# Attention layers of a vision tower: patch queries of both images on 128 partitions, class queries in rows of their own, q and k projected by halves of the heads

**Profile.** One profiled execution on the slowest core, in us unless ns is written; L12 is line 12 of the kernel. 1 busy time (PEld: TensorE's weight loads), 2 busy tenths in 40 slices (PEclk: granted clock), 3 DMA queues, 4 the chain that ended last, 5 costly groups with the idle time before them and its releaser, 6 DMA issues.

```text
span 292.4 us, 7072 instructions; the slowest of 8 cores (287.6 to 292.4 us)
## 1 busy us (share of the span) xinstructions
PE 271.6 (93%) x2598; PEld 235.3 (80%) x2598; DVE 115.6 (40%) x301; ACT 99.7 (34%) x303; POOL 62.3 (21%) x82
## 2 busy tenths in 40 slices
PE   7899998999798999999799989899998978999996
PEld 7788984988498999988499849899998835898674
DVE  2336368335844212214823494521221275152421
ACT  2234138322834232402732364323231503303450
POOL 7101125021510322201511151032224020000020
PEclk9999999899999999999979999999999995558999
DMA  6999989897516299894507550529200000000000
GB/s 132 286 261 245 286 287 305 270 243 209 197 11 235 69 236 278 224 298 168 186 6 242 179 200 30 165 44 300 90 3 2 0 0 2 2 2 0 1 2 16
DMA packets 26033, 41.77 MB, mean 143 GB/s; under 512 B 11848, under 2 KB 18184, under 8 KB 26000
## 3 DMA queue, kind: packets, MB, share of 16 engines
q1 hardware_dynamic: 25856, 41.13, 47.6%
q10 hardware_dynamic: 144, 0.20, 0.2%
HBM read 41.22 MB, written 0.10 MB: 141 GB/s over the span
## 4 chain that ended last, share of the span: by engine, by line
PE 78%; DVE 10%; issue 5%; DMA 3%; ACT 2%; POOL 1%; SPq 0%; DVEq 0%; ACTq 0%; POOLq 0%
PE bank L1179 76%; DMA ring<-in_weights 3%; DVE kz L997 2%; DVE big L946 2%; ACT big L706 1%; PE bank L1382 1%; DVE sm L962 1%; DVE big L1004 1%; DVE bias L1110 1%; DVE v L1021 1%; POOL big L551 1%; DVE mx L953 1%; DVE sm L963 0%; ACT big L701 0%; PE bank L1606 0%
## 5 line engine op out<-in xcount | busy, mean ns | idle before, releaser
L1179 PE MATMUL bank<-big,ring 128*128 128x130 f32 (+1 forms) x640 | 67.8, 280 | 0.4 <-issue 0.2
L1179 PEld LDWEIGHTS bank<-big,ring 128*128 128x128 f32 (+1 forms) x640 | 60.4, 170 | 6.3 <-issue 4.1
L1179 PE MATMUL bank<-xn,ring 128*128 128x130 f32 (+1 forms) x384 | 35.2, 278 | 0.0
L1179 PEld LDWEIGHTS bank<-xn,ring 128*128 128x128 f32 (+1 forms) x384 | 33.4, 189 | 1.0
L576 POOL TENSOR_TENSOR big<-big 128x390 f32<-128x390 f32 x16 | 17.6, 1118 | 60.8 <-ACT big L767 31.8
L1179 PE MATMUL bank<-ug,ring 128*128 128x130 f32 (+1 forms) x288 | 28.7, 282 | 0.5 <-DVE ug L939 0.5
L1071 DVE TENSOR_TENSOR big<-big 128x390 f32<-128x390 f32 x16 | 12.1, 768 | 42.5 <-ACT big L767 35.7
L1179 PEld LDWEIGHTS bank<-ug,ring 128*128 128x128 f32 (+1 forms) x288 | 25.7, 189 | 2.5 <-issue 1.5
L767 ACT ACTIVATE big<-bank 128x390 f32<-128x390 f32 x32 | 13.7, 502 | 36.6 <-PE bank L1179 36.6
L1179 PE MATMUL bank<-big,v 128*128 128x130 f32 (+2 forms) x192 | 21.0, 342 | 1.4 <-DVE big L1004 1.4
L1179 PEld LDWEIGHTS bank<-big,v 128*128 128x128 f32 (+2 forms) x192 | 17.9, 197 | 2.1 <-issue 1.8
(11 more groups left out here) (190 smaller groups left out, 351.3 us busy)
## 6 DMA issues: line engine op xcount, KB each, us to landing
ring<-in_weights SPq DMA_DIRECT2D x55, 576.0 KB, 6.3
ring<-in_weights SPq DMA_DIRECT2D x16, 384.0 KB, 6.6
ring<-in_weights SPq DMA_DIRECT2D x1, 480.0 KB, 7.7
ring<-in_weights SPq DMA_DIRECT2D x1, 292.0 KB, 3.0
big<-in_patches SPq DMA_DIRECT2D x1, 192.0 KB, 3.6
big<-in_patches ACTq DMA_DIRECT2D x1, 192.0 KB, 3.8
ring<-in_weights SPq DMA_DIRECT2D x4, 48.0 KB, 6.1
ring<-in_weights SPq DMA_DIRECT2D x3, 64.0 KB, 6.1
```

Source lines behind the costliest of these rows:

```text
L1179: return pe.matmul(dst, lhs, rhs, start=start, stop=stop)
```

**Starting point.**

| | before |
|---|---|
| time, median of 3 | 294.32 us (294.19 to 294.47) |
| span of the profiled execution, slowest core (core 6) | 292.4 us |
| spans of the 8 cores | 287.6 to 292.4 us |
| PE busy | 271.6 us (93%) |
| PE weight loads busy | 235.3 us (80%) |
| DVE, ACT, POOL busy | 115.6, 99.7, 62.3 us (40, 34, 21%) |
| chain of waits, by engine | PE 78%, DVE 10%, issue 5%, DMA 3%, ACT 2%, POOL 1% |
| granted TensorE clock, mean of core 6 | 0.947 |

**Reference program.**

```python
def _L0_ffn_ref(x, ...):                       # x: [16, 65, 192]
    b, s, d = x.shape                          # H, DK = 12, 64
    bias = relative_position_bias(rel_emb, s)  # [1, 12, 65, 65]
    h = x
    for i in range(4):
        nx = t5_layer_norm(h, ln1[i])          # w * x * rsqrt(mean(x*x) + eps)
        q = (nx @ attn_q[i]).reshape(b, s, H, DK)
        k = (nx @ attn_k[i]).reshape(b, s, H, DK)
        v = (nx @ attn_v[i]).reshape(b, s, H, DK)
        scores = jnp.einsum('bqhd,bkhd->bhqk', q, k) + bias
        attn = jax.nn.softmax(scores, axis=-1)
        ctx = jnp.einsum('bhqk,bkhd->bqhd', attn, v).reshape(b, s, H * DK)
        h = h + ctx @ attn_o[i]
        nx = t5_layer_norm(h, ln2[i])
        ...                                    # relu ffn; layers 1 and 3 add 8 experts, top 2
```

**Patch.** Scores, softmax and probabilities go from four units of 65 partitions to two halves of the heads on 128 partitions: 64 patch queries of image 0 and 64 of image 1. The two class queries go apart: POOL spreads them into `class_q`, two images x 12 heads come out in rows of their own (`class_P`), and they have a bias of their own, filled once by four small DMAs. The score and context matmuls become matmuls of 64 x 64 corners of the array; k is no longer padded with zeros. q and k are projected for the first half of the heads, their scores are computed, and then the rest of the projection follows; for the second chunk of features the q and k weights of one half share a slot, so their loads have three parts. `rcol` is turned out of `rstd` by six matmuls of one column, and the matmuls that gave it from the squares, and the square roots for it, are gone. The exponentials take one instruction per half and one for the class rows. Some of the evictions move between DVE, ACT and POOL. The bias on 128 partitions needs more matmuls and copies ahead of the layers.

```diff
-PARTS = {"a_qv": 3, "a_o": 5, "b_sc": 3, "b_o": 3}
+PARTS = {"a_qv": 3, "a_o": 5, "b_sc": 3, "b_o": 3} | {f"{_m}{_l}": 3 for _m in "qk" for _l in range(LAYERS)}
...
-        rcol = sb("rcol", [N, IMAGES])
-        bias = sb("bias", [N, HEADS, N])
...
+        rcol = sb("rcol", [128, 4])
+        bias = sb("bias", [128, 2, 2, FH, N])
+        class_bias = sb("class_bias", [128, N])
+        class_P = sb("class_P", [128, N])
+        class_mx = sb("class_mx", [128, 1])
+        class_sm = sb("class_sm", [128, 1])
+        class_q = sb("class_q", [128, IMAGES, FC * 32])
+        in_half = sb("in_half", [128, 2])
+        bias_row = sb("bias_row", [1, HEADS, N])
         qT = sb("qT", [128, FC, T])
         kz = sb("kz", [128, FC, IMAGES, 2 * N])
         v = sb("v", [128, IMAGES, F])
         big = sb("big", [128, 9408])
-        mx = sb("mx", [N, IMAGES, HEADS])
-        sm = sb("sm", [N, IMAGES, HEADS])
+        mx = sb("mx", [128, 2, HB])
+        sm = sb("sm", [128, 2, HB])
...
-        P = part(N, 2, IMAGES, HB * N)
-        PT = part(128, 2, IMAGES, HB * N)
+        P = part(128, 2, HB * N)
+        PT = part(128, FC, 2, IMAGES, N)
...
+        kT = kz.rearrange("p j i n -> p (j i n)")[:, 0:FC * T].rearrange("p (j t) -> p j t", j=FC)
...
+        def turned(h, r):
+            return (PT[0:N, h * FH:(h + 1) * FH, r, :, 1:],
+                    bank[0:N, 2 * h + r, 0:FH * 128].rearrange("p (j i q) -> p j i q", j=FH, i=IMAGES))
...
+                if name[:-1] in ("q", "k") and name[0] == name[:-1]:
+                    l, half = name[-1], "qk".index(name[0])
+                    wq, wk = (a["weights"][ENTRY[m + l]] for m in "qk")
+                    own, rows = slice(half * D1, (half + 1) * D1), slice(D1 * (1 - half), D1 * (2 - half))
+                    other = wq if half else wk
+                    return [(slot[own, :], w[own, :]), (slot[rows, 0:F], w[rows, 0:F]), (slot[rows, F:], other[own, F:])]
...
+                    wait(pool, l_rs, 1, 1)
+                    wait(pool, l_xc, 1, 2)
+                    pool.tensor_tensor(uT[:, :, :], xc[:, :, :], over(ln_rstd[:, :], 2), ALU.mult).then_inc(l_done.sem, 1)
...
+                def class_queries(h):
+                    wait(pool, q_ev, layer, h + 1)
+                    for r in range(2):
+                        at = h * FH * 32 + r
+                        pool.tensor_scalar(class_q[:, :, at:at + 2 * 34 + 1:34], qT[:, h * FH:(h + 1) * FH, 0:T:N].rearrange("p j i -> p i j"),
+                                           in_half[:, r:r + 1], None, ALU.mult).then_inc(q_class.sem, 1)
+                def by_head(h, x, op):
+                    p = P[:, h, :].rearrange("p (h k) -> p h k", h=HB)
+                    return pool.tensor_tensor(p, p, x[:, h, :].unsqueeze(2).broadcast_to([128, HB, N]), op)
+                class_queries(0)
+                class_queries(1)
+                for h in range(2):
+                    wait(pool, p_max, layer, (1, 2)[h])
+                    by_head(h, mx, ALU.add).then_inc(p_sub.sem, 1)
+                for h in range(2):
+                    wait(pool, p_inv, layer, (1, 3)[h])
+                    by_head(h, sm, ALU.mult).then_inc(p_nrm.sem, 1)
...
+            def bias_columns(s, half):
                 k0, k1 = BSPLIT[s] * BK, min(N, BSPLIT[s + 1] * BK)
...
+                return (bias[:, half, :, :, k0:k1],
+                        bank[:, s, 0:(k1 - k0) * HEADS].rearrange("p (k h j r) -> p h r j k", h=2, j=FH, r=2)[:, half])
+            act.wait_ge(t_bias, 1)
+            for half in range(2):
+                act.activation(*bias_columns(0, half), ACT.Copy).then_inc(t_bev, 1)
...
                 inverse_root(rstd[:, :], bank[:, 6 if which else 7, 0:T], eps6, n_rs)
...
+                act.activation(bias_row[:, :, k0:k1], bank[0:1, (2, 5)[s], 0:(k1 - k0) * HEADS].rearrange("p (k h) -> p h k", h=HEADS),
+                               ACT.Copy).then_inc(t_brow, 1)
...
+            act.wait_ge(t_brow, 2)
+            act.wait_ge(c_mem, 7)
+            for i in range(IMAGES):
+                for half in range(2):
+                    at = i * D1 + half * HP
+                    act.dma_start(class_bias[at:at + HB, :], bias_row[:, half * HB:(half + 1) * HB, :]).then_inc(s_cb, 16)
             ln_block(1)
...
+                def queries(h):
                     wait(act, q_full, layer, h + 1)
-                    act.activation(qT[:, h * FH:(h + 1) * FH, :], chunks(bank[:, h], FH), ACT.Copy).then_inc(q_ev.sem, 1)
-                for u in range(4):
-                    exp(layer, u)
+                    act.activation(qT[:, h * FH:(h + 1) * FH, :], chunks(bank[:, 2 * h + 1], FH), ACT.Copy).then_inc(q_ev.sem, 1)
+                def exp(h):
+                    wait(act, p_sub, layer, h + 1)
+                    act.activation(P[:, h, :], P[:, h, :], ACT.Exp).then_inc(p_exp.sem, 1)
                 def values(h, i):
                     wait(act, v_full, layer, 2 * i + h + 1)
                     act.activation(v[0:N, i, h * HB * DK:(h + 1) * HB * DK], bank[0:N, VBANK[h][i], 0:HB * DK], ACT.Copy,
-                                   scale=rcol[:, i:i + 1]).then_inc(v_act.sem, 1)
+                                   scale=rcol[0:N, 1 + i:2 + i]).then_inc(v_act.sem, 1)
+                def transposed(h):
+                    wait(act, pt_full, layer, h + 1)
+                    act.activation(*turned(h, 1), ACT.Copy).then_inc(pt_act.sem, 1)
+                queries(0)
                 wait(act, n_rc, layer, 1)
+                act.activation(rcol[:, :], bank[:, 5, 0:4], ACT.Copy).then_inc(n_rc.sem, 1)
+                queries(1)
+                wait(act, n_rc, layer, 2)
+                exp(0)
+                values(0, 0)
+                wait(act, p_max, layer, 3)
+                act.activation(class_P[:, :], class_P[:, :], ACT.Exp, bias=class_mx[:, :],
+                               accum_out=class_sm[:, :]).then_inc(p_exp.sem, 1)
+                exp(1)
                 values(0, 1)
                 values(1, 0)
...
+                transposed(0)
+                wait(act, c_full, layer, 1)
+                act.activation(cT[:, 0:FH, :], chunks(bank[:, 4], FH), ACT.Copy).then_inc(c_ev.sem, 1)
+                transposed(1)
...
+            dve.wait_ge(t_bias, 2)
+            for half in range(2):
+                k0, k1 = BSPLIT[1] * BK, N
+                dve.tensor_copy(bias[:, half, :, :, k0:k1],
+                                bank[:, 1, 0:(k1 - k0) * HEADS].rearrange("p (k h j r) -> p h r j k", h=2, j=FH, r=2)[:, half]
+                                ).then_inc(t_bev, 1)
...
+            dve.wait_ge(s_cb, 64)
...
+                def keys(h):
                     wait(dve, k_full, layer, h + 1)
...
+                    dve.tensor_tensor(kT[:, h * FH:(h + 1) * FH, :], chunks(bank[:, 2 * h], FH), over(rstd[:, :], FH),
+                                      ALU.mult).then_inc(k_ev.sem, 1)
+                def biased(h):
+                    wait(dve, s_full, layer, h + 1)
+                    dve.scalar_tensor_tensor(P[:, h, :].rearrange("p (r x) -> p r x", r=2), bank[:, 2 * h:2 * h + 2, 0:FH * N],
+                                             rcol[:, 0:1], bias[:, h].rearrange("p r j k -> p r (j k)"),
+                                             ALU.mult, ALU.add).then_inc(p_add.sem, 1)
+                def largest(h, n):
+                    wait(dve, p_add, layer, n)
+                    dve.tensor_reduce(mx[:, h, :], P[:, h, :].rearrange("p (h k) -> p h k", h=HB), AX.X, ALU.max,
+                                      negate=True).then_inc(p_max.sem, 1)
+                def inverse(h, n):
+                    wait(dve, p_exp, layer, n)
+                    step(dve.reduce_sum(sm[:, h, :], P[:, h, :].rearrange("p (h k) -> p h k", h=HB), AX.X))
+                    dve.reciprocal(sm[:, h, :], sm[:, h, :]).then_inc(p_inv.sem, 1)
+                def transposed(h):
+                    wait(dve, pt_full, layer, h + 1)
+                    if not h:
+                        for i in range(IMAGES):
+                            at = 3 * 128 + i * D1
+                            src = bank[0:N, 0, at:at + D1].rearrange("p (h x) -> p h x", h=2)[:, :, 0:HB]
+                            dst = PT[0:N, :, :, i, 0].rearrange("p (h j) r -> p h (j r)", h=2)
+                            dve.tensor_copy(dst, src).then_inc(pt_dve.sem, 1)
+                    dve.tensor_copy(*turned(h, 0)).then_inc(pt_dve.sem, 1)
+                keys(0)
+                wait(dve, n_rc, layer, 2)
+                biased(0)
+                keys(1)
+                largest(0, 1)
+                biased(1)
+                largest(1, 2)
+                dve.scalar_tensor_tensor(class_P[:, :], bank[:, 2, FH * N:FH * N + N], rcol[:, 3:4], class_bias[:, :],
+                                         ALU.mult, ALU.add).then_inc(p_add.sem, 1)
+                wait(dve, p_add, layer, 3)
```

(187 more changed lines are left out.)

119 lines of the change are left out of this document (21 added, 98 removed).

**Outcome.** The edit cost 2.9% of the run time.

The changed kernel is slower: ratio 1.0286, 95% interval 1.0237 to 1.0335, which with 294.4 us before is 302.8 us. I had forecast 289.3 us.

A forecast was written before the change was run, and what follows sets the result against it. It took each layer's middle stretch to be held by four units' softmax passing through DVE, ACT and POOL. Saving 6.5 us in four layers, less about 1.5 us of setup, gave 5 us less: 289.3 us, range 283 to 296.

The forecast's parts named there:

- One layer ends some 1.6 us earlier.: Attention layer, walked through by durations: the output projection ends some 1.6 us earlier, 6.5 us in four layers.
- the halved passes: Softmax in each layer's middle stretch: four units become two, halving elementwise passes, so DVE loses about 4 us per layer.
- little earlier: Start of each layer's scores: PE must project the second half first, so the pipeline starts little earlier than now.
- The class rows and copies give back about half of 4 us.: DVE in each layer: class rows, small copies and longer waits between two units return about half of 4 us saved.
- The same pass time on 128 partitions.: Softmax passes: 0.62 us on DVE and 0.83 us on POOL, the same on 128 partitions as on 65.
- PE comes out nearly even: Score and context matmuls: more but smaller; PE saves or loses about 1 us per layer, depending on overlap of corners.
- The first branch: Score and context matmuls: if corners of the array overlap in pairs, PE saves about 1 us per layer.
- Layer 0's clock of 0.75 may stay as it is.: Layer 0 behind the softmax: two long exchanges instead of four short ones may leave the clock at 0.75.
- About 1.5 us of setup.: Ahead of the layers: the wider bias, the class rows and their DMAs cost about 1.5 us.
- The rival.: Attention layers: non-overlapping small matmuls and exposed POOL, DVE, class chain cost 0.5 to 1 us each; 297 us; slower 0.22.

**Why the prediction was wrong.**

The prediction was 289.3 us, 5 us faster; the change made the kernel 8.5 us slower (302.8 for 294.3 us).

**The main cause.** The layers gained nothing at full clock, and PE's waits cost the slowest core twice, as waits and as lost clock; the lost clock is the largest part. (1) The class rows' bias comes by four small DMAs that ACT issues at 32 us, and the first k eviction waits for them; on the slowest core that is 1.1 us, up to 2.5 us on others, on top of a start of the layers 1.1 us later. (2) In each layer PE has gaps of 0.81, 1.22 (in layer 1 1.57) and 1.05 us (in layer 3 1.2) close together ahead of the contexts (before: 0.3, 0.7 to 1.06 and 0.3 us, in layer 1 0.6, 0.8 and 0.3). Among or behind them the granted clock falls to half in 12 of 32 cases (8 cores, 4 layers), and the stretch from the first context matmul to the end of the layer takes up to 9.25 us, not 6.57. On the slowest core the layers took 91.2 us: 82.4 at full clock, 1.1 of DMA wait and 7.7 us of lost clock, where the slowest core before lost 3.2 us (85.4 in all). 4.5 us of clock, 1.1 of DMA, 1.1 of later start and 0.2 at full clock, with some 0.5 us elsewhere, are the 7.4 us between the spans of 292.4 and 299.8 us. Filling the gaps with matmuls whose result nobody reads brought the changed kernel from 1.028 to 1.007 of the time before. Since the kernel before also gains by filling (0.990), about half of that 2% is loss that the change added. The rest, 1.7% between the two filled kernels, is mostly layer 0: on the slowest core of the filled one the wait for the DMAs cost 1.8 us and the clock lost behind it 2.8 us; with the DMAs issued early both were gone on all 8 cores.

This is the account of the slowest core, which sets the time. The average core lost no more clock in the layers than before, 3.3 us in both kernels. The falls are about as many (16, four of them in layer 0's middle stretch, against 17), but one costs up to 2.7 us and not 1.6, and four of them met on the slowest core, where before no core had more than three. The mean span grew by 4.8 us all the same: 1.1 of later start, 1.3 of DMA wait, 0.2 else in the layers, and 2.1 us behind the layers (110.1 for 108.0 us). That last stretch took 105.8 to 110.8 us by core in either kernel, with a part of 10 to 24 us at half clock late in it, and 108.8 us in the mean when the changed kernel was profiled again; that its 2.1 us belong to the change is not shown, and on the slowest cores it took 110.7 and 110.2 us.

The PE timelines show the clock by the matmuls' durations. "TensorE: Matmul & The Clock Gate" of the Trainium skill, in its section "Why this matters for your kernels", warns of idle gaps between bursts of matmuls; the traces here agree in kind only: the clock fell behind gaps of 0.3 to 1.6 us that come in a row, shorter ones than the section names.

**"One layer ends some 1.6 us earlier."** This is the step that failed first: 6.5 us in four layers were forecast, and at full clock they take 82.4 us for 82.2, a layer 20.3 to 20.8 us in both kernels. The forecast had the gain come from the halved passes. They took nothing off the middle, from the first score to the first context matmul: it takes 10.0 to 10.4 instead of 8.65 to 9.0 us, and without the class rows still 8.74 (9.1 in layer 1). As the timelines read, the first contexts wait for one unit's passes in turn, and each pass takes as long as before (0.62 us for the biased scores, 0.84 for 0.83 on POOL). What was gained lies elsewhere: the first scores come 1.0 us earlier after the norm's moments, where the forecast had "little earlier" (0.94 us of the projection now stands behind them), and the end is 0.27 us shorter.

**"The class rows and copies give back about half of 4 us."** As busy time the term was somewhat too large, and it was wrong in place. DVE's busy time in a layer fell by 3.4 us and not by 2, of which the class rows had given back 1.4 (8.82 us with them, 7.42 without). But they lie on the chain: without class rows the middle took 8.74 us, so they cost 1.27 us per layer, 5.1 us in four. In the filled kernel leaving them out took the time from 1.007 to 0.986 of before, on another chip. They stand in DVE's queue between the second half's maximum and the last copy; layer 1, core 2 (start, us):
```profile
79.01 0.56 DVE L1034 TENSOR_REDUCE mx<-big 128x6 f32<-128x390 f32 x1
79.49 0.28 DVE L1059 SCALAR_TENSOR_TENSOR class_P<-bank,rcol,class_bias 128x65 f32<-128x65 f32 x1
79.87 0.22 DVE L1062 TENSOR_REDUCE class_mx<-class_P 128x1 f32<-128x65 f32 x1
80.01 0.55 DVE L1039 TENSOR_REDUCE sm<-big 128x6 f32<-128x390 f32 x1
80.66 0.19 DVE L1040 RECIPROCAL sm<-sm 128x6 f32<-128x6 f32 x1
80.77 0.16 DVE L1065 RECIPROCAL class_sm<-class_sm 128x1 f32<-128x1 f32 x1
81.03 0.85 DVE L1067 TENSOR_SCALAR class_P<-class_P,class_sm 128x65 f32<-128x65 f32 x1
81.80 0.54 DVE L1039 TENSOR_REDUCE sm<-big 128x6 f32<-128x390 f32 x1
82.45 0.19 DVE L1040 RECIPROCAL sm<-sm 128x6 f32<-128x6 f32 x1
82.91 0.61 DVE L1070 TENSOR_SCALAR v<-bank,rcol 65x384 f32<-65x384 f32 x1 [0.27 <-issue]
83.45 0.24 DVE L1049 COPY big<-bank 65x12 f32<-65x12 f32 x2
83.60 0.54 DVE L1050 COPY big<-bank 65x384 f32<-65x384 f32 x1
```
PE's first transposes ended at 82.93 us, and the copy that the contexts wait for began at 83.60: it stands behind the second half's sum, an eviction of v and the class copies. Without the class rows, and at full clock, the layer takes 19.1 to 19.5 us, 1.2 to 1.6 us less than before. That is near the forecast's 1.6 us by luck: it comes from the earlier scores and the shorter end, and the forecast had the class rows in.

**"The same pass time on 128 partitions."** Right: biased scores 0.62 us on 128 as on 65 partitions, POOL 0.84 for 0.83.

**"PE comes out nearly even", 1 us less if corners overlap in pairs and 1 us more if not.** The first branch held, and more. Layer 1 at full clock, before (core 6), then changed (core 6; us, busy of PE, PEld, DVE, ACT, POOL, granted clock, DMA share, GB/s):
```profile
65.52:86.31 20.79, 19.05 (x161) 15.15 (x161) 12.32 (x28) 9.93 (x40) 6.09 (x8) 1.00 0.48 148
66.35:87.21 20.86, 17.32 (x226) 12.64 (x226) 8.91 (x22) 6.44 (x15) 5.74 (x10) 1.00 0.47 145
```
PE is busy 1.7 us less. 24 instructions of 64 x 64 corners took 0.58 us together, so both halves' scores with the class ones took 1.7 us (0.58, 0.55, 0.58) instead of 2.85. "TensorEngine Tiling (Array Packing)" of the Trainium skill says under Key Properties that tiles operate independently; the 0.58 us agree. PE work saved became PE idle time, since the waits for DVE and POOL set the end of the middle stretch.

**"Layer 0's clock of 0.75 may stay as it is."** This took one row as a property of layer 0. In the traces of the kernel before the clock falls in any layer (in layers 0 to 3 on 3, 6, 7 and 1 of the cores), and in the changed kernel, with its longer gaps, a fall costs up to 2.7 us, not 1.4 to 1.6. On the slowest core this step is 4.5 of the 7.4 us.

**"About 1.5 us of setup."** The start came 1.1 us later, but the wait for the DMAs behind it, 1.1 to 2.5 us on six of the eight cores, was not in the sum, nor the clock lost behind it.

**The rival.** The forecast for the slower side, 297 us, said that small matmuls would not overlap and that the chain of DVE, POOL and class rows would be exposed. Its second half held in part (the class rows cost 1.27 us per layer), its first did not, and it had no clock in it.

**What to carry to other kernels.**

Before counting saved passes, ask where PE will wait: fewer and larger units in a softmax chain took 3.4 us per layer off DVE's busy time here and, class rows apart, left the time to the first contexts as it was, while PE's gaps grew from 1.3 to 1.7 us per layer to 3.1 to 3.4. A few gaps close together can cost the clock of what follows, and the slowest of eight cores is the one on which such losses meet, so read all eight and their mean. Compare layers at full clock and at fallen clock apart; a few matmuls to nowhere, where the trace shows a gap, both test the cause and pay here. Rows that are few (class queries) cost a pass each on the chain, and a small DMA behind a full weight stream must be issued well ahead of its use.

**What the runs showed of the hardware beyond this.**

Four DMAs of 1.5 KB each were slow while the weights streamed (242 GB/s from 32.0 to 41.3 us): on the slowest core ACT spent 3.4 us on issuing them, the last from 34.9 us on, and the eviction that waited for them began at 41.2 us. Issued early by POOL they took 4.2 to 6.6 us to land (median of the four, by core).

A level of the clock between the two, 0.81, held for 155 to 160 us on four to six cores in the profiled executions of the three changed kernels without the DMA wait (DMAs early, DMAs early and filled, no class rows). In the runs' mean clocks it shows as pairs: cores 0 and 1, 2 and 3, 4 and 5, or 6 and 7 are down together at 0.86 to 0.88, one to three pairs in each of the 15 runs of these kernels. The filled kernel had it in none of 8 runs, the kernel before filled in none of 10, the changed kernel in 2 of 8, and the kernel before, which has no such wait either, in 3 of 24. "TensorE: Matmul & The Clock Gate" of the Trainium skill describes, in its section "Seeing it yourself", a peak-current limiter that takes a whole die to 13/16. The 0.81 agrees with its level; that single pairs fall does not agree with a whole die, and the measurement decides. Whether all cores starting the layers more in step brings it on was not tried and stays open.
